# Expert results accumulated by the scatter itself and loaded once, with 24 edge row buffers in place of 16

## The diff under test

There are two parts. Edge stage: the row buffers and the 0/1 matrices stand in three sets of eight instead of two. One semaphore serves two neighbouring buffers, and TensorE waits once for both. The loop over the mix chunks has three chunks in its body on VectorE and TensorE. The third set stands in part of the large buffer that experts used before, so no expert is loaded during the edge stage (three were) and all sixteen are loaded in the second pass. Expert part: the stored row gets two more words, the token's two weights. The normalised rows are also stored into the sum in HBM. Each gathered slot takes its weight from the row, ScalarE multiplies the expert's result by it, and the scatter adds to the sum in HBM. Each scatter waits until the one before has landed. The end loads one tensor instead of three, and VectorE takes three instead of two of the five final additions of a group.

```diff
+SETS = 3
-VECTOR_ADDS = (3, 4)
+VECTOR_ADDS = (1, 3, 4)
-        msgs = [big[:, 3 * D * k + D:3 * D * k + 2 * D] for k in range(2 * GB)]
+        msgs = [big[:, 3 * D * k + D:3 * D * k + 2 * D] for k in range(SETS * GB)]
-        xn2_rows = nc.dram_tensor("xn2_rows", (N, D), F32).ap()
-        moe_rows = nc.dram_tensor("moe_rows", (2 * N + 2 * SLOT, D), F32).ap()
+        xn2_rows = nc.dram_tensor("xn2_rows", (N, D + 2), F32).ap()
+        sum_rows = nc.dram_tensor("sum_rows", (N + 2 * SLOT, D), F32).ap()
...
+        def chunks_by_three(eng, chunk):
+
+            chunk(1, 1, None)
+            with eng.Fori(0, (CHUNKS - 4) // 3) as i:
+                for r in range(3):
+                    chunk(i * 3 + (2 + r), 2 + r, i)
...
-            early = range(-(-2 * GB * 3 * D // 2048), phase // 2048)
+            early = range(-(-SETS * GB * 3 * D // 2048), phase // 2048)
...
-                    sp.wait_ge(s.x2_add, 2 * i)
+                    sp.wait_ge(s.x2_add, 3 * i // 2)
                 load_expert(e)
+            sp.wait_ge(s.weight_ok, 1)
+            sp.dma_start(tiled(xn2_rows)[:, :, D:D + 2], weight).then_inc(s.weight_in, 16)
...
-                for view, dram in ((pick0, moe_rows[0:N]), (pick1, moe_rows[N:2 * N]), (own, xn2_rows)):
-                    for lo, hi in ((0, 112), (112, P)):
-                        sp.dma_start(view[lo:hi, rows, :], tiled(dram)[lo:hi, rows, :]).then_inc(fin_in[g], 16)
+                for lo, hi in ((0, 112), (112, P)):
+                    sp.dma_start(pick0[lo:hi, rows, :], tiled(sum_rows[0:N])[lo:hi, rows, :]).then_inc(rows_in[g], 16)
...
             for n in range(NQ):
-                if n >= 2 * GB:
-                    pool.wait_ge(s.agg_mm, n - (2 * GB - 1))
-                pool.indirect_dma_start(msgs[n % (2 * GB)], None, msg_rows,
-                                        bass.IndirectOffsetOnAxis(edge_idx[:, n:n + 1], 0)).then_inc(msgs_in[n % (2 * GB)], 16)
+                slot = n % (SETS * GB)
+                if n >= SETS * GB:
+                    pool.wait_ge(s.agg_mm, n - (SETS * GB - 1))
+                pool.indirect_dma_start(msgs[slot], None, msg_rows,
+                                        bass.IndirectOffsetOnAxis(edge_idx[:, n:n + 1], 0)).then_inc(msgs_in[slot // 2], 16)
...
-                pool.dma_start(tiled(xn2_rows)[:, bass.ds(g * G, G), :], xn2[:, turn, :, :]).then_inc(xn2_out[turn], 16)
+                pool.dma_start(tiled(xn2_rows)[:, bass.ds(g * G, G), 0:D], xn2[:, turn, :, :]).then_inc(xn2_out[turn], 16)
+                pool.dma_start(tiled(sum_rows[0:N])[:, bass.ds(g * G, G), :], xn2[:, turn, :, :]).then_inc(xn2_out[turn], 16)
...
-                    pool.wait_ge(s.tokT_mm, n - 3)
+                    pool.wait_ge(s.tokT_ok, n - 3)
...
-                pool.wait_ge(s.y_ok, n + 1)
-                pool.indirect_dma_start(moe_rows, bass.IndirectOffsetOnAxis(tok_scatter[:, n:n + 1], 0),
-                                        y_rows[:, n % 2, :], None).then_inc(y_out[n % 2], 16)
+                pool.wait_ge(s.y_scaled, n + 1)
+                if n:
+                    pool.wait_ge(y_out[(n - 1) % 2], 16 * ((n - 1) // 2 + 1))
+                pool.indirect_dma_start(sum_rows, bass.IndirectOffsetOnAxis(tok_scatter[:, n:n + 1], 0),
+                                        y_rows[:, n % 2, :], None, compute_op=ALU.add).then_inc(y_out[n % 2], 16)
...
+            def scale_tile(n, turn):
+                act.wait_ge(s.tokT_ok, n + 1)
+                act.wait_ge(s.y_ok, n + 1)
+                act.activation(y_rows[:, turn, :], y_rows[:, turn, :], ACT.Copy,
+                               scale=slot_weight[:, bass.ds(n, 1)]).then_inc(s.y_scaled, 1)
...
+                dve.scalar_tensor_tensor(slot_weight[:, bass.ds(n, 1)], tok_rows[:, j % 4, D + 1:D + 2], not_second[:, bass.ds(n, 1)],
+                                         tok_rows[:, j % 4, D:D + 1], ALU.add, ALU.min)
...
-                dve.wait_ge(fin_in[g], 6 * 16)
+                dve.wait_ge(rows_in[g], 64)
                 for t in tiles:
-                    last = dve.scalar_tensor_tensor(pick0[:, t, :], pick0[:, t, :], weight[:, t, 0:1], own[:, t, :], ALU.mult, ALU.add)
-                step(last)
-                for t in tiles:
-                    last = dve.scalar_tensor_tensor(pick1[:, t, :], pick1[:, t, :], weight[:, t, 1:2], pick0[:, t, :], ALU.mult, ALU.add)
-                step(last)
-                for t in tiles:
-                    last = dve.bn_stats(stats[:, t, :], pick1[:, t, :])
+                    last = dve.bn_stats(stats[:, t, :], pick0[:, t, :])
...
-            def agg_pair(n, turn, q, rounds):
-
+            def agg_pair(first, q, trips=None):
+
+                n, turn, rounds = batch_set(first, trips)
                 if q == 0:
                     pe.wait_ge(s.hot_src_ok, n + 1)
                 if not (at(n, (0,)) and q < 2):
                     pe.wait_ge(s.agg_add, n * GB + 2 * q - 2)
+                pe.wait_ge(msgs_in[(turn * GB + 2 * q) // 2], rounds * 32)
                 for k in (2 * q, 2 * q + 1):
                     slot = turn * GB + k
-                    pe.wait_ge(msgs_in[slot], rounds * 16)
...
-            with pe.Fori(1, CHUNKS - 2) as u:
-                q_chunk(u, 2, 2)
+            chunks_by_three(pe, lambda u, first, trips: q_chunk(u, 2, 2, first, trips))
```

More of the change, by code:

```diff
@@ L95, in __init__ @@
     def __init__(self, sem):
-        self.x_in = sem("x_in")
         self.edges_in = sem("edges_in")
@@ L101, in __init__ @@
         self.proj_in = sem("proj_in")
-        self.extra_in = sem("extra_in")
-        self.bias_zero = sem("bias_zero")
+        self.broadcast_in = sem("broadcast_in")
         self.bias_in = sem("bias_in")
@@ L107, in __init__ @@
         self.w_in = sem("w_in")
-        self.late_in = sem("late_in")
         self.consts = sem("consts")
@@ L218, in __init__ @@
         self.y_ok = sem("y_ok")
+        self.weight_ok = sem("weight_ok")
+        self.weight_in = sem("weight_in")
+        self.y_scaled = sem("y_scaled")
         self.beta_ok = sem("beta_ok")
@@ L309, in program @@
         unused = c.take([NT])
-        out_row = c.take([NT])
+        not_second = c.take([NT])
         trash = c.take([NT // 2, 2])
@@ L345, in program @@
         m = Region(mid, 0, 4352)
-        tok_rows = m.take([4, D])
+        tok_rows = m.take([4, D + 2])
+        slot_weight = m.take([NT])
         tokT = m.take([2, 2, 128])
@@ L359, in program @@
         pick0 = m.take([T, D], parts=P)
-        pick1 = m.take([T, D], parts=P)
-        own = m.take([T, D], parts=P)
         b = Region(big, 0, NX * 2048)
@@ L415, in program @@
         b = Region(big, phase, sort_end)
-        msgs = [big[:, 3 * D * k + D:3 * D * k + 2 * D] for k in range(2 * GB)]
-        hot_src = big[:, 0:2 * GB * 3 * D].rearrange("p (a k c) -> p a k c", a=2, k=GB)[:, :, :, 2 * D:2 * D + 128]
+        msgs = [big[:, 3 * D * k + D:3 * D * k + 2 * D] for k in range(SETS * GB)]
+        hot_src = big[:, 0:SETS * GB * 3 * D].rearrange("p (a k c) -> p a k c", a=SETS, k=GB)[:, :, :, 2 * D:2 * D + 128]
         kv = b.take([2, 4, 128])
@@ L480, in program @@
         m_out = [sem(f"m_out{j}") for j in range(G)]
-        msgs_in = [sem(f"msgs_in{k}") for k in range(2 * GB)]
+        msgs_in = [sem(f"msgs_in{k}") for k in range(SETS * GB // 2)]
         tok_in = [sem(f"tok_in{k}") for k in range(4)]
@@ L484, in program @@
         y_out = [sem(f"y_out{k}") for k in range(2)]
-        fin_in = [sem(f"fin_in{g}") for g in range(T // G)]
+        rows_in = [sem(f"rows_in{g}") for g in range(T // G)]
         block = ctx.enter_context(nc.Block())
@@ L506, in at, with batch_set @@
             return isinstance(t, int) and t in tiles
+        def batch_set(n, trips=None):
+            if trips is None:
+                return n, n % SETS, n // SETS + 1
+            return n + trips * 12, n % SETS, n // SETS + 1 + trips * (12 // SETS)
+        def chunks_by_three(eng, chunk):
[3 more added lines that the diff above has]
+                    chunk(i * 3 + (2 + r), 2 + r, i)
         def apart(eng):
@@ L523, in load_x @@
                 for lo, hi in ((0, 112), (112, P)):
-                    sp.dma_start(x_sb[lo:hi, G * g:G * g + G, :], xt[lo:hi, G * g:G * g + G, :]).then_inc(s.x_in, 16)
+                    sp.dma_start(x_sb[lo:hi, G * g:G * g + G, :], xt[lo:hi, G * g:G * g + G, :]).then_inc(rows_in[g], 16)
             load_x(0)
             sp.dma_start(raw_w[:, 0:6, :], Wqkv.rearrange("(k p) c -> p k c", p=128)).then_inc(s.raw_in, 16)
-            sp.wait_ge(s.bias_zero, 1)
+            sp.wait_ge(s.dve_chain, 1)
             for view, dram in SMALL:
@@ L535, in _ @@
             for g in range(1, T // G):
-                sp.wait_ge(s.x_in, 32 * g)
+                sp.wait_ge(rows_in[g - 1], 32)
                 load_x(g)
             for view, dram in EXTRA:
-                sp.dma_start(view, dram).then_inc(s.extra_in, 16)
```

(109 more changed lines are left out.)

## The program it belongs to

```python
# x (3125, 256); src, dst (50000,)
xn = layernorm(x)
msgs = mlp(xn[dst]); agg = segment_sum(msgs, src, 3125)     # 50000 edges
x = x + mlp(xn + agg) + attention_like_mix(xn)
h = layernorm(x)                                            # 3125 tokens
logits = h @ gate_w + gate_b
topk_vals, topk_idx = top_k(logits, 2)                      # 2 of 16 experts
topk_w = softmax(topk_vals)
moe = sum_k topk_w[k] * (relu(h @ w1[e_k] + b1[e_k]) @ w2[e_k] + b2[e_k])
out = x + layernorm(h + moe) * gamma + beta
```

## Baseline

| what | value |
|---|---|
| median of 3 runs | 1475.48 us (1473.43 to 1477.89) |
| profiled execution, its own time | 1475.71 us |
| its span | 1474.0 us |
| granted TensorE clock over the span | 0.905 |
| PE / DVE / ACT / POOL busy | 1123.6 / 911.9 / 529.9 / 875.0 us |
| 500 to 900 us: DMA share by hundreds | 0.30, 0.30, 0.29, 0.37 |
| 1040 to 1120 us (second pass): PE busy, DMA share | 61.78 of 80 us, 0.57 |
| 1180 to 1300 us (expert loop): PE busy, DMA share | 120.00 of 120 us, 0.22 |
| 1400 to 1474 us (end): PE / DVE / POOL busy, DMA share | 0 / 49.13 / 31.66 us, 0.64 |
| combining passes of VectorE, 25 operations each | 15.9 and 15.6 us |
| GpSimd at the end: 25 multiplications, 15 additions | 20.8 and 11.4 us |

### Its profile

How to read it: one execution, slowest core, us unless ns; L and a number is a source line. 1 busy time by engine, 2 the same in 40 slices (tenths; PEclk the granted TensorE clock), 3 DMA queues, 4 the chain that set the end, 5 groups by cost and what they waited for, 6 DMA issues and landing times.

```text
span 1474.0 us, 24547 instructions
## 1 busy us (share of the span) xinstructions
PE 1123.6 (76%) x6668; PEld 788.2 (53%) x6669; DVE 911.9 (62%) x2128; ACT 529.9 (36%) x1408; POOL 875.0 (59%) x968
## 2 busy tenths in 40 slices
PE   6799969899757787777768767777882799999800
PEld 4576534334334454544445544445772699999800
DVE  7699979999945554545555545654458334433366
ACT  3567746777312222223223222322430133332312
POOL 5362249999876676667776666662002378755426
PEclk9899979999988988989998899999995799999955
DMA  5000000000032322232232333334660322222292
GB/s 156 16 27 15 16 11 1 0 0 0 25 93 87 90 89 90 88 89 87 88 92 85 89 117 118 117 87 68 208 205 18 111 68 71 71 71 68 61 257 90
DMA packets 50220, 115.78 MB, mean 79 GB/s; under 512 B 11114, under 2 KB 24784, under 8 KB 50041
## 3 DMA queue, kind: packets, MB, share of 16 engines
q0 software_dynamic: 26832, 74.54, 17.6%
q1 hardware_dynamic: 23336, 40.64, 9.3%
HBM read 97.15 MB, written 17.99 MB: 78 GB/s over the span
## 4 chain that ended last, share of the span: by engine, by line
PE 49%; issue 16%; DVE 14%; another core or an unknown queue 6%; POOL 5%; DMA 3%; DVEq 3%; ACT 2%; SPq 1%; POOLq 0%; ACTq 0%
PE bank L1798 13%; PE bank L2049 8%; PE bank L2060 8%; POOL big L647 3%; DVE node_buf L1260 3%; PE bank L1858 2%; PE bank L1743 2%; PE bank L1850 2%; DVE big L1187 2%; PE bank L1963 2%; PE bank L1760 2%; DVEq L1260 1%; PE bank L1669 1%; DVE big L1213 1%
## 5 line engine op out<-in xcount | busy, mean ns | idle before, releaser
L706 POOL DMA_INDIRECT big<-msg_rows,const x416 | 428.9, 1031 | 185.7 <-issue 102.3
L1260 DVE TENSOR_TENSOR node_buf<-node_buf,bank 125x256 f32 x416 | 174.3, 419 | 265.4 <-PE bank L1798 124.3
L1798 PE MATMUL bank<-big 128*128 128x256 f32 x832 | 250.7, 428 | 60.0 <-DVE node_buf L1260 43.6
L1798 PEld LDWEIGHTS bank<-big 128*128 128x128 f32 x832 | 158.3, 208 | 112.9 <-DVE node_buf L1260 57.6
L951 ACT ACTIVATE big<-bank 128x500 f32<-128x500 f32 (+1 forms) x208 | 110.7, 570 | 252.1 <-remote 165.8
L1187 DVE TENSOR_SCALAR big<-bank,big 125x416 bf16<-125x416 f16 x400 | 180.8, 480 | 0.6 <-PE bank L1669 0.6
L691 POOL TENSOR_TENSOR big<-big 125x512 f32<-125x512 f32 x125 | 142.2, 1173 | 11.1 <-PE bank L1743 10.1
L1045 ACT ACTIVATE mid<-bank,const 128x128 f32<-128x128 f32 x256 | 73.0, 368 | 208.3 <-PE bank L2049 190.0
L647 POOL TENSOR_TENSOR big<-big 125x256 f32<-125x256 f32 (+1 forms) x100 | 55.2, 552 | 112.8 <-ACT big L772 106.9
L2060 PE MATMUL bank<-big,mid 128*128 x512 | 121.0, 380 | 0.0
L1669 PE MATMUL bank<-big 125*128 125x416 bf16 x400 | 102.2, 347 | 21.6 <-DVE big L1187 9.3
(11 more groups left out here) (304 smaller groups left out, 2016.5 us busy)
## 6 DMA issues: line engine op xcount, KB each, us to landing
big<-L_ffn_w SPq DMA_DIRECT2D x32, 512.0 KB
big<-msg_rows,const POOLq DMA_INDIRECT x416
big<-moe_rows SPq DMA_DIRECT2D x10, 560.0 KB
msg_rows<-big SPq DMA_DIRECT2D x25, 125.0 KB
xn_rows<-mid POOLq DMA_DIRECT2D x5, 625.0 KB, 5.9
x_buf<-x SPq DMA_DIRECT2D x5, 560.0 KB
big<-xn_rows SPq DMA_DIRECT2D x5, 560.0 KB
out<-big SPq DMA_DIRECT2D x5, 560.0 KB
```

The source lines that it names most:

```text
L706: pool.indirect_dma_start(msgs[n % (2 * GB)], None, msg_rows, bass.IndirectOffsetOnAxis(edge_idx[:, n:n + 1], 0)).then_inc(msgs_in[n % (2 ...
L1260: dve.tensor_tensor(rows, rows, agg_ps[2 * half + j][0:P, :], ALU.add).then_inc(s.agg_add, 1)
L1798: mm(agg_ps[k % 4], hot_src[:, turn, k, :], msgs[slot], start=True, stop=True, skip_group_check=True).then_inc(s.agg_mm, 1)
```

## On the chip

New time over old: 1.038, so slower.

The changed kernel took 1533.37 us (median of 8 runs, 1529.34 to 1536.29) against 1477.89 us for the kernel before on the same chip: a ratio of 1.038, with a 95% interval of 1.0362 to 1.0397. It is slower by about 55 us. The profiled execution took 1532.4 us with a span of 1530.7 us, 56.7 us above the span of before.

What follows compares the result with a forecast made beforehand. It took GpSimd's gather queue as the edge stage's floor, TensorE as pacing the expert loop and GpSimd as bounding the new end. Sum: 1475.5 - 28 - 33 + 14 = 1428 us, between 1392 and 1484.

Steps and rivals of the forecast that it cites:

- the price of the serial scatters: Expert loop: each scatter waits for the last landing, put at 3.4 to 4.5 us; at about 3.95, 64 tiles cost 14 us.
- The gain at the end: After the last expert result: one load, no combining passes, GpSimd's multiplications and additions as bound; 77 us becomes 44.5, gaining 33.
- The gain of the edge stage: Edge stage: twenty-four buffers and a loop branching a third as often take about 28 us out of about 590.
- The second pass: Second pass: three more expert loads and doubled row stores cost 0 to 5 us, mostly hidden by the routing.
- strongest other side: Expert loop: accumulating scatter takes 5 us to land, 83 us lost, kernel 1497 us; slower by over 0.3% got 0.19.

## Looking back

### Why the prediction was wrong

The forecast was 1428 us, faster by 47 us; the kernel took 1533.37 us and was slower by 3.8%.

**The main cause is the expert loop, and the step that failed is the price of the serial scatters.** The kernel lost its time because each accumulating scatter waits for the landing of the one before, which makes a cycle of 4.85 us a tile where TensorE needs 3.73 us. The prediction put the landing of an accumulating scatter at 3.4 to 4.5 us, took 3.95 us, and took this for the loop's pace as well, so 64 tiles would cost 14 us. The landing came out at about 4.05 us in the changed kernel. That the guess was near was luck, as nothing in the kernel before shows an accumulating scatter. What was missing is the stretch from one landing to the next start on GpSimd: 0.79 us in each tile, or about 50 us over 63 steps. Between the first and the last scatter it lost (4.854 - 3.697) x 63 = 72.9 us instead of 14. Two runs bear the cause out. With the adding taken from the scatters and the wait kept, the pace was 3.75 us a tile and the kernel took 1467.87 us. With all scatters adding, into two arrays in turn, so that each waits only for the one two before, the pace was 3.80 us and the kernel took 1470.27 us. The kernel before took 1485.53 us on that chip. So neither the wait nor the slower scatter costs much by itself; they cost in series. The rest adds up too: with plain serial stores the kernel was 17.7 us faster than the one before, and the gain at the end less the losses of the second pass and the edge stage, all given below, is 31.1 - 6.3 - 8.2 = 16.6 us.

The Trainium skill, page "DMA: Bandwidth & Descriptors", section "Rules for kernel authors", says that an accumulating DMA reads its destination and writes it later with nothing holding the bytes in between, and that one must wait for the earlier DMA's semaphore. This is why the change has the wait; that bytes would be lost without it, no run here tried. What the traces add is the price of obeying: one full round trip per tile.

**The gain at the end came as forecast.** One load in place of three and no combining passes were to save 33 us. From the start of the last scatter to the end of the span it took 77.0 us before and 45.9 us after, 31.1 us less, with GpSimd's multiplications and additions as the new bound, as said: they carry the chain of waits from 1499.07 to 1525.24 us, where 26 us were forecast.

**The gain of the edge stage did not come.** The prediction read GpSimd's waits for TensorE, 44.1 us between 500 and 950 us, as time that more buffers would give back, and took 28 us for it and the longer loop. It also placed the stage at 442 to 1030 us, about 590 us; from the first gather to the last edge matmul it ran from 394.7 to 1017.7 us. With 24 buffers GpSimd waited 49.9 us in the same stretch, and the stage took 631.2 us instead of 623.0 (634.2 us in a second trace of the changed kernel). Those waits were not the limit. The trace of the kernel before gave a warning: TensorE's edge matmuls and their weight loads waited 101.2 us in all for VectorE's adds, and 50.5 us for nothing that the trace names, which is the most that gathered rows can account for. When the producer that waits for free buffers is ahead of its consumer, its waits only say that it is ahead: the last gather started at 1003.9 instead of 1007.4 us, and the last matmul at 1025.7 instead of 1017.7. The edge part alone, put on the kernel before, made it slower by 0.4% (0.26 to 0.55%).

The third set itself is the likeliest source of this loss, but its mechanism is open. In all five traces with three sets VectorE and TensorE pause early in the stage, and VectorE's adds resume near 440 us instead of 429 us. At 500 us these kernels had done 49 to 52 of the 416 adds, where those with two sets had done 57 or 58. With two sets put back in the changed kernel the stage still took 631.6 us, but on a chip on which two kernels with three sets took 637.7 and 635.7 us. Neither trace records what VectorE and ScalarE waited for in the pause. Three things are not separated here: the moved expert loads, none of which falls in the pause, the semaphores that serve two buffers each, which no run put back, and the granted clock, whose mean from 390 to 1040 us was 0.91 in the only trace of the kernel before and 0.86 to 0.89 in the others. That the length of the loop body plays a part was not shown.

**The second pass** was put at 0 to 5 us and cost 6.3 us between the last edge matmul and the first token gather. VectorE waits there for the doubled row stores: the chain of waits of the changed kernel has a piece of 10.69 us at 1116.01 us for the store of the last group into the sum, and VectorE stands 6.28 us for it. It isn't the added expert loads. With the edge part alone, which loads all sixteen experts in this pass but stores the rows once, the stretch took 1154.4 - 1026.0 = 128.4 us, against 128.7 before; with three loads back in the edge stage and the stores doubled it was 1160.1 - 1026.4 = 133.7 us, against 135.0 in the changed kernel.

The sum by the measured stretches: 0 to +8 us for the edge stage, +6 for the second pass, +73 for the loop, -31 for the end, so +48 to +56 us. The prediction's strongest other side, a pace of 5 us a tile with a loss of 83 us, was close to what happened in the loop, but for another reason: it had the landing at 5 us, where the landing took about 4.05 us and the way to the next start the rest. It still gave only 1497 us for the whole, as it kept the edge stage's gain of 28 us.

### What to carry to other kernels

When a change puts an operation in series with itself (a wait for the own landing before the next issue), its pace is landing plus everything between the landing and the next start, and that whole cycle must be compared with the pace of the engine that bounds the loop; a landing just above the engine's pace is already a loss. Where results need only be summed at the end, two independent sums that take turns hide the round trip, at the price of starting and loading as many arrays, which no run here measured. A producer's waits for free buffers are no gain to be had until a wait of the consumer for data is shown beside them. And a stage is compared between traces of one chip, as the kernel before alone took 1485.53 us on one chip and 1477.54 us on another.

### What the runs showed of the hardware

- A scatter of 128 rows of 1 KB that adds to HBM took about 4.05 us from its start to its landing (single ones 3.74 to 5.38); the plain one took 2.41 us in the kernel before.
- It also holds GpSimd for longer: a median of 1.83 us in the changed kernel, 1.59 us with two sums, against 0.99 us for the plain store in the same place and 1.18 us in the kernel before.
- From a landing that GpSimd waited for to the next scatter's recorded start it took about 0.79 us, 0.71 to 0.75 us of it behind the wait itself. Where an engine's result came last it was shorter: 0.28 us in the median from VectorE's result in the kernel before, and as much from ScalarE's result in the kernel with serial plain stores, where the same two waits stand before the scatter. VectorE, waiting for the same landings in the changed kernel, started 0.02 to 0.11 us after all but one of them. Why GpSimd takes longer after a landing no run here shows.
- Adding costs the DMA engines time as well: between 1180 and 1380 us their mean busy share was 0.45 with two sums and 0.23 with plain scatters, at nearly the same pace and bytes (67 and 68 GB/s). Between 1200 and 1380 us they moved 9001 packets with two sums and 4610 with plain scatters, for 12.36 and 12.65 MB.
